# Cross-attention kernel: the batch mask as a 97th contraction row, three score banks and one value bank

**Profile.** One profiled execution on the slowest core, in us unless ns is written; L12 is line 12 of the kernel. 1 busy time (PEld: TensorE's weight loads), 2 busy tenths in 40 slices (PEclk: granted clock), 3 DMA queues, 4 the chain that ended last, 5 costly groups with the idle time before them and its releaser, 6 DMA issues.

```text
span 6218.2 us, 96197 instructions
## 1 busy us (share of the span) xinstructions
PE 5881.9 (95%) x30232; PEld 4692.5 (75%) x30234; DVE 3049.6 (49%) x5283; ACT 2280.6 (37%) x4200; POOL 1588.0 (26%) x2038
## 2 busy tenths in 40 slices
PE   7989599999998996999999999999999999999998
PEld 6879455555556885788888888888888888888887
DVE  4433588888886776222233333333333333234554
ACT  2222588888884443111133332332323322231111
POOL 0002566666663333322100000000000000002332
PEclk9999799999999997999999999999999999999999
DMA  3344322222223333452344434443444333344555
GB/s 139 132 158 125 86 68 69 67 70 72 69 68 116 135 128 112 148 197 101 123 142 142 138 138 142 145 152 125 138 142 142 135 135 135 114 142 172 206 203 198
DMA packets 312459, 803.52 MB, mean 129 GB/s; under 512 B 68608, under 2 KB 104096, under 8 KB 311616
## 3 DMA queue, kind: packets, MB, share of 16 engines
q1 hardware_dynamic: 188864, 385.95, 20.1%
q0 software_dynamic: 65776, 223.12, 10.9%
q10 hardware_dynamic: 57744, 193.49, 7.9%
HBM read 596.22 MB, written 231.37 MB: 133 GB/s over the span
## 4 chain that ended last, share of the span: by engine, by line
PE 60%; DVE 0%; issue 0%; ACT 0%; POOL 0%; DVEq 0%; POOLq 0%
PE e_gu L115 12%; PE e_gu L113 12%; PE e_gu L114 12%; PE e_y_ps L115 6%; PE e_y_ps L113 6%; PE e_y_ps L114 6%; PE e_xt_ps L1524 3%; PE e_at_ps L1562 1%; DVE e_y_out L1486 0%; DVE e_y_out L1477 0%; DVE e_xt_lo L128 0%; DVE e_at_lo L128 0%; DVE e_act L1496 0%; ACT e_act L1424 0%; ACT e_xt_hi L1393 0%
## 5 line engine op out<-in xcount | busy, mean ns | idle before, releaser
L1496 DVE TENSOR_TENSOR e_act<-e_act,e_gu 128x512 f32<-128x512 f32 x209 | 143.5, 687 | 1383.8 <-ACT e_act L1424 1383.8
L556 POOL TENSOR_SCALAR a_sm<-a_sm,a_rsum 128x512 f32<-128x512 f32 x1024 | 689.2, 692 | 424.2 <-DVE a_rsum L639 424.2
L633 DVE CUSTOM_DVE_ANT_0 a_sm<-a_s,a_bias 128x512 f32<-128x512 f32 x1024 | 698.4, 687 | 188.4 <-POOL a_bias L550 109.1
L586 ACT ACTIVATE a_sm<-a_sm,a_least 128x512 f32<-128x512 f32 x1024 | 727.0, 714 | 47.5 <-DVE a_least L633 47.5
L1424 ACT ACTIVATE e_act<-e_gu 128x512 f32<-128x512 f32 x209 | 124.7, 597 | 1645.0 <-PE e_gu L115 1645.0
L703 PE MATMUL a_tp<-a_ident,a_sm 128*128 128x128 f32 x4096 | 646.5, 282 | 40.5 <-POOL a_sm L556 38.7
L113 PE MATMUL e_y_ps<-e_w_hi,e_at_hi 128*128 128x512 f32 x1672 | 669.6, 400 | 7.3 <-DVE e_at_lo L128 7.3
L113 PE MATMUL e_gu<-e_w_hi,e_xt_hi 128*128 128x512 f32 x1712 | 675.8, 395 | 0.0
L115 PE MATMUL e_gu<-e_w_lo,e_xt_hi 128*128 128x512 f32 x1712 | 667.7, 390 | 0.0
L114 PE MATMUL e_gu<-e_w_hi,e_xt_lo 128*128 128x512 f32 x1712 | 667.0, 390 | 0.0
L115 PE MATMUL e_y_ps<-e_w_lo,e_at_hi 128*128 128x512 f32 x1672 | 653.7, 391 | 0.0
(11 more groups left out here) (211 smaller groups left out, 10691.9 us busy)
## 6 DMA issues: line engine op xcount, KB each, us to landing
opening_raw<-in_w SPq DMA_DIRECT2D x408, 512.0 KB, 4.8
y_rows<-e_y_out ACTq DMA_DIRECT2D x145, 512.0 KB, 2.6
a_qs<-q_parts SPq DMA_DIRECT2D x192, 256.0 KB, 4.4
q_parts<-q_q_out POOLq DMA_DIRECT2D x64, 512.0 KB, 2.9
opening_x<-h_rows POOLq DMA_DIRECT2D x64, 512.0 KB, 5.0
e_base<-base_rows ACTq DMA_DIRECT2D x64, 512.0 KB, 6.6
y_rows<-h_rows SPq DMA_DIRECT2D x48, 512.0 KB, 4.7
q_x_in<-in_x SPq DMA_DIRECT2D x32, 512.0 KB, 3.5
```

What stands on the lines that cost most here:

```text
L556: nc.gpsimd.tensor_scalar(sm[r][:, n, :], sm[r][:, n, :], rsum[:, r, n:n + 1], 1.0, ALU.mult, ALU.mult).then_inc(p_norm, 1)
L586: nc.scalar.activation(sm[r][:, n, :], sm[r][:, n, :], ACT.Exp, bias=least[:, r, n:n + 1], scale=-1.0, accum_out=total[:, r, n:n + 1]).the ...
L633: nc.vector.tensor_tensor_reduce(out=sm[r][:, n, :], in0=s1[n % 2][:, :], in1=bias[:, n, :], scale=-SCALE, scalar=3.0e38, op0=ALU.add, op1 ...
L1496: nc.vector.tensor_tensor(act_sb[:, :], act_sb[:, :], gu[:, 1, :], ALU.mult).then_inc(act_ready, 1)
```

**Old kernel.**

| What | Value |
| --- | --- |
| Time, median of 3 runs | 6222.78 us (6221.34 to 6227.78) |
| Profiled execution, its own time | 6220.16 us |
| Its span in the profile | 6218.2 us |
| PE busy | 5881.9 us (95%) |
| PEld busy | 4692.5 us (75%) |
| DVE busy | 3049.6 us (49%) |
| ACT busy | 2280.6 us (37%) |
| POOL busy | 1588.0 us (26%) |
| Attention stage, first score to last value copy | 642 to 1899 us of the span |

**Task.**

```python
q = (layernorm(x) @ Wq.T + bq)        # [8, 8 groups, 4 heads, 512, 32]
k = context @ Wk.T + bk               # [8, 8 groups, 512, 32]
v = context @ Wv.T + bv
scores = einsum('bgrqd,bgkd->bgrqk', q, k) / sqrt(32)
scores = where(mask_SxS2_bc0[q, k], -inf, scores)       # one 512 x 512 mask for all
scores = where(mask_BxS2_bk0[b, k], -inf, scores)       # one row of 512 keys per batch
w = softmax(scores)
x = x + tanh(g_xattn) * (einsum('bgrqk,bgkd->bgrqd', w, v).reshape(8, 512, 1024) @ Wo.T + bo)
x = x + tanh(g_ffn) * mixture_of_experts(x)             # 32 experts, 4 per token, and a shared one
```

**Modification.** The batch row of the mask, times -1e30, is made once while the keys are projected and kept in DRAM. In the attention it is loaded as a 97th row of the keys, against a 97th row of ones in the queries, so that the score matmul adds it. VectorE then adds only the shared mask tile, which never changes, and GpSimd builds no mask tiles in the attention. Scores go over three banks of PSUM and the values have one, which ScalarE copies out instead of VectorE. On VectorE a slot's order becomes reciprocal, right half, four masked tiles; on ScalarE four exponentials and then the left half.

```diff
@@ attention, tiles
-        D3 = 3 * HD
+        D3, ROWS = 3 * HD, 3 * HD + 1
+        BANK = [q % 3 for q in range(NQ - 1)] + [1]
+        REUSE = [next(d for d in range(1, NQ) if BANK[(q - d) % NQ] == BANK[q]) for q in range(NQ)]
-        qs = [t.sb(f"qs{s}", [D3, HPG, SEQ], F32R) for s in range(2)]
-        ks = [t.sb(f"ks{s}", [D3, SEQ], F32R) for s in range(2)]
+        qs = [t.sb(f"qs{s}", [ROWS, HPG, SEQ], F32R) for s in range(2)]
+        ks = [t.sb(f"ks{s}", [ROWS, SEQ], F32R) for s in range(2)]
-        s1 = [t.ps(f"s1_{s}", [P, SEQ]) for s in range(2)]
+        s1 = [t.ps(f"s1_{s}", [P, SEQ]) for s in range(3)]
-        pv = [t.ps(f"pv{s}", [P, SEQ]) for s in range(2)]
+        pv = t.ps("pv", [P, SEQ])
@@ sync: load
+                    batch = (quarter + slot // RING) // 2
+                    sp.dma_start(ks[slot % 2][D3:ROWS, :].bitcast(F32), mask_rows[bass.ds(batch, 1), :])\
+                        .then_inc(qk_in[slot % 2], 16)
@@ gpsimd
-                        if slot == RING - 1 and r == 0 and within(i + 1, STEPS):
-                            row_of_batch((quarter + 1) // 2, quarter * 2 + 4)
-                            for n in range(ST):
-                                pool.wait_ge(s1_least, i * NQ + (NQ - ST + n + 1))
-                                addend(n)
@@ scalar
+                def values_out(i, half, slot):
+                    act.wait_ge(pv_ready, i * ST + ST)
+                    after(act, o_stored[slot % 2], half * 16)
+                    carry(act, ticks)
+                    nc.scalar.copy(o_out[:, slot % 2, :], pv[:, :]).then_inc(pv_out, 1)
                     for r in range(HPG):
                         k, head = item(i, r, 2)
                         for n in range(ST):
-                            if n == 2:
-                                left_keys(i, r, slot)
                             if within(k, STEPS):
                                 exponentials(k, head, n)
-                        if r == 2 and within(i - 2, STEPS):
+                            if n == 1 and r == 0 and within(i - 2, STEPS):
+                                values_out(i - 2, quarter * 2 + (slot - 2) // 2, slot)
+                        left_keys(i, r, slot)
+                        if r == 1 and within(i - 2, STEPS):
                             store(i - 2, slot % 2)
@@ vector
-                    nc.vector.tensor_tensor_reduce(out=sm[r][:, n, :], in0=s1[n % 2][:, :], in1=bias[:, n, :],
+                    nc.vector.tensor_tensor_reduce(out=sm[r][:, n, :], in0=s1[BANK[r * ST + n]][:, :], in1=ms[:, n, :],
                     for r in range(HPG):
+                        k, head = item(i, r, 1)
+                        if within(k, STEPS):
+                            invert(k, head)
                         if r > 0:
                             right_keys(i, r - 1, slot)
                         elif within(i - 1, STEPS):
                             right_keys(i - 1, HPG - 1, slot + 1)
-                        if r == 0 and within(i - 2, STEPS):
-                            values_out(i - 2, quarter * 2 + (slot - 2) // 2, slot)
-                        if slot == RING - 1 and r == 1 and within(i + 1, STEPS):
-                            dve.wait_ge(bias_ready, quarter * ST + 2 * ST)
+                        k, head = item(i, r, 3)
                         for n in range(ST):
-                            k, head = item(i, r, 3)
                             if within(k, STEPS):
                                 masked(k, head, n)
-                            if n == 0:
-                                k, head = item(i, r, 1)
-                                if within(k, STEPS):
-                                    invert(k, head)
@@ tensor
-                    after(pe, s1_least, i * NQ + (r * ST + n - 1))
-                    nc.tensor.matmul(s1[n % 2][:, :], qs[slot % 2][:, r, n * P:(n + 1) * P], ks[slot % 2][:, :],
+                    q = r * ST + n
+                    after(pe, s1_least, i * NQ + (q + 1 - REUSE[q]))
+                    nc.tensor.matmul(s1[BANK[q]][:, :], qs[slot % 2][:, r, n * P:(n + 1) * P], ks[slot % 2][:, :],
                                      start=True, stop=True).then_inc(s1_ready, 1)
@@ tensor: values
-                        after(pe, pv_out, i - 1)
+                        after(pe, pv_out, i)
```

More of the change, by code:

```diff
@@ L315, in _, with project_keys @@
                 in_pairs(pe, BATCH, step)
-def project_keys(nc, ctx_t, context, bk_col, bv_row, k_parts, v_rows):
+def project_keys(nc, ctx_t, context, bk_col, bv_row, k_parts, v_rows, mask_b, mask_rows):
     with ExitStack() as ctx:
@@ L330, in project_keys @@
         bv = t.sb("bv", [P, KV], F32)
+        mask_raw = t.sb("mask_raw", [BATCH, SEQ], U8)
+        mask_row = t.sb("mask_row", [BATCH, SEQ], F32)
         k_out = t.sb("k_out", [P, 2, 2, SEQ], F32R)
@@ L339, in project_keys @@
         k_stored, v_stored = t.sems("k_stored", 2), t.sems("v_stored", 2)
+        mask_in, mask_ready, mask_stored = t.sem("mask_in"), t.sem("mask_ready"), t.sem("mask_stored")
         kv = k_parts.rearrange("(n p) h t -> n p h t", p=P)
@@ L350, in _ @@
                 sp.dma_start(c_in[1][:, :, :], cv[1]).then_inc(c_loaded[1], 16)
+                sp.dma_start(mask_raw[:, :], mask_b).then_inc(mask_in, 16)
                 with sp.Fori(1, BATCH // 2) as j:
@@ L358, in _ @@
             def _(pool):
+                pool.wait_ge(mask_in, 16)
+                nc.gpsimd.tensor_scalar(mask_row[:, :], mask_raw[:, :], MASKED, None, ALU.mult).then_inc(mask_ready, 1)
+                pool.wait_ge(mask_ready, 1)
+                pool.dma_start(mask_rows, mask_row[:, :]).then_inc(mask_stored, 16)
                 with pool.Fori(0, BATCH) as b:
@@ L366, in _ @@
                             .then_inc(v_stored[k % 2], 16)
+                pool.wait_ge(mask_stored, 16)
                 for m in range(MK):
@@ L445, in _, with attention @@
                 in_pairs(pe, BATCH, step)
-def attention(nc, q_parts, k_parts, v_rows, mask_s, mask_b, o_cols, wo_t, w):
+def attention(nc, q_parts, k_parts, v_rows, mask_s, mask_rows, o_cols, wo_t, w):
     with ExitStack() as ctx:
@@ L455, in attention @@
         NQ = HPG * ST
-        D3 = 3 * HD
+        D3, ROWS = 3 * HD, 3 * HD + 1
+        BANK = [q % 3 for q in range(NQ - 1)] + [1]
+        REUSE = [next(d for d in range(1, NQ) if BANK[(q - d) % NQ] == BANK[q]) for q in range(NQ)]
         ident = t.sb("ident", [P, P], F32)
-        qs = [t.sb(f"qs{s}", [D3, HPG, SEQ], F32R) for s in range(2)]
-        ks = [t.sb(f"ks{s}", [D3, SEQ], F32R) for s in range(2)]
+        qs = [t.sb(f"qs{s}", [ROWS, HPG, SEQ], F32R) for s in range(2)]
+        ks = [t.sb(f"ks{s}", [ROWS, SEQ], F32R) for s in range(2)]
         vs = [t.sb(f"vs{s}", [P, ST, HD], F32) for s in range(RING)]
         ms = t.sb("ms", [P, ST, SEQ], BF16)
-        mb_raw = t.sb("mb_raw", [P, BATCH, SEQ], U8)
-        mb = t.sb("mb", [P, SEQ], BF16)
-        bias = t.sb("bias", [P, ST, SEQ], BF16)
         sm = [t.sb(f"sm{s}", [P, ST, SEQ], F32) for s in range(RING)]
@@ L472, in attention @@
         ms_raw = o_out[:, :, :].rearrange("p o t -> p (o t)").bitcast(U8)
-        s1 = [t.ps(f"s1_{s}", [P, SEQ]) for s in range(2)]
+        s1 = [t.ps(f"s1_{s}", [P, SEQ]) for s in range(3)]
         tp = [t.ps(f"tp{s}", [P, 2, SEQ]) for s in range(2)]
-        pv = [t.ps(f"pv{s}", [P, SEQ]) for s in range(2)]
-        s_id, s_mask, mb_in = t.sem("ident"), t.sem("mask"), t.sem("mb_in")
-        s_addend, mb_ready, bias_ready = t.sem("addend"), t.sem("mb_ready"), t.sem("bias_ready")
+        pv = t.ps("pv", [P, SEQ])
+        s_id, s_mask, s_addend, s_ones = t.sem("ident"), t.sem("mask"), t.sem("addend"), t.sem("ones")
         qk_in, v_in = t.sems("qk_in", 2), t.sems("v_in", RING)
@@ L503, in _, with load @@
                              mask_s.rearrange("(k p) t -> p k t", p=P)).then_inc(s_mask, 16)
-                sp.dma_start(mb_raw[:, :, :].rearrange("p b t -> p (b t)"),
-                             mask_b.rearrange("b t -> (b t)").partition_broadcast(P)).then_inc(mb_in, 16)
-                def load(i, slot):
+                def load(i, quarter, slot):
                     after(sp, s1_ready, (i - 1) * NQ)
@@ L523, in _ @@
                 for i in range(2):
-                    load(i, i)
+                    load(i, 0, i)
                     load_values(i, i)
@@ L528, in step @@
                     if within(i + 2, STEPS):
-                        load(i + 2, slot + 2)
+                        load(i + 2, quarter, slot + 2)
                         load_values(i + 2, slot + 2)
@@ L538, in _ @@
                 make_identity(nc, pool, ident, s_id)
[L539 to L550, removed]
                 def normalise(i, r):
@@ L557, in normalise @@
                                                 ALU.mult).then_inc(p_norm, 1)
-                row_of_batch(0, 2)
-                pool.wait_ge(s_addend, 1)
-                for n in range(ST):
```

(34 more changed lines are left out.)

**Predicted.** The attention stage, with VectorE nearly always busy in regular steps, was taken to pass its savings to the whole. 112 (rebuilds) + 3 (start) + 32 (shorter steps) = 147 us off 6222.78 gives about 6076 us, range 6045 to 6110.

**Effect.** Faster: a run takes 3.1% less time than it did.

The changed kernel takes 6029.06 us (6028.63 to 6035.16, 4 runs) against 6223.45 us for the kernel before on the same chip, a ratio of 0.9688 with a 95% interval of 0.9675 to 0.970: 194 us less. The prediction was 6076 us with a range of 6045 to 6110 us.

What follows compares the result with a forecast made beforehand.

Steps and rivals of the forecast that it cites:

- The rebuild of the mask tiles: Attention, every fourth step: removing fifteen rebuilds at 7.5 us saves 112 us, plus 3 us for the one at the start.
- the mean over 13 steps: Attention before the change: 18.77 us a step, against 16.90 us without a rebuild; the 1.87 us difference gave 7.5 us a rebuild.
- The cost of a rebuild: Attention, every fourth step: 7.5 us, a VectorE wait of 6.17 us for GpSimd and the pipeline's refilling behind it.
- The failed step: Regular attention step: 16.4 us instead of 16.90 us, 0.5 us less, or 32 us over 64 steps.
- the first steps: Start of the attention, where ScalarE and GpSimd also split the output weights: these steps keep their time.
- near 4.1 us a slot: Attention slot on TensorE and VectorE after the change: both come out near 4.1 us.
- ScalarE's 4.05 us: Attention slot on ScalarE: 3.87 us of exponentials and left half, plus a quarter of the value copy; 16.2 us a step.
- The case for a slower kernel: Attention: ScalarE's late left half delays TensorE's transposes, 256 slots grow 1.2 us, about 6230 us; chance of slower 0.03.
- The 97th row: Score matmul in attention: the extra row costs nothing, its small load covered by loads made a step ahead.

**Why the prediction was right in direction and too small in size.**

**The rebuild of the mask tiles was sized well, and it is the larger part.** The forecast took 7.5 us for a rebuild, fifteen times, and 3 us at the start: 115 us. With the mask row alone put into the kernel before, and everything else as it was, the kernel took 6105.66 us against 6229.6 us, 124 us less by the medians; in the traces the last value copy came 119.0 us earlier, of 192.8 us for the whole change. Every fourth step fell from about 24.9 to 17.1 us, the others stayed at 16.91 us. The parts are 2.6 us at the start, 6.4 us for the first rebuild and 7.9 us for each of the other fourteen. The 7.5 us came out low because the mean over 13 steps was taken four times, as if it held 3.25 rebuilds; it held three, and (244.0 - 13 x 16.90) / 3 is 8.1 us. A turn of the loop, which stays, costs 0.2 us of that.

**The cost of a rebuild was more than its wait, as forecast, and a slower clock is part of the rest.** VectorE waited 6.17 us for GpSimd, but the step was 8.0 us longer in the mean. The windows of the kernel before around one rebuild (busy us of PE, PEld, DVE, ACT and POOL with instruction counts, granted clock, DMA share, GB/s):

```profile
976.00:984.00 8.00, 2.48 (x18) 1.21 (x10) 1.83 (x4) 4.30 (x11) 6.68 (x8) 0.91 0.58 131
984.00:992.00 8.00, 7.77 (x38) 4.98 (x38) 5.56 (x18) 2.65 (x6) 3.86 (x6) 0.67 0.00 0
992.00:1000.00 8.00, 7.50 (x51) 4.43 (x50) 7.67 (x18) 7.37 (x18) 4.50 (x8) 1.00 0.08 33
```

TensorE's first score behind the rebuild:

```profile
984.23 0.79 PE L692 MATMUL a_s<-a_ks,a_qs 96*128 96x512 f32 x1 [5.75 <-DVE a_least L633]
```

After TensorE had stood still for 5.75 us, its granted clock over the next 8 us was 0.67, a mix of its two levels (1.2 and 2.4 GHz), and the first score took 0.79 us instead of 0.49 us. VectorE then waited 0.36, 0.58 and 1.28 us for scores. With the mask row alone the granted clock from 984 to 992 us is 1.00. How the rest divides between the clock and the refilling of the pipeline was not measured. The Trainium skill ("TensorE: Matmul & The Clock Gate", section "What's actually happening") says that the slower clock is the default and that activity lifts it, and the trace agrees: in the changed kernel, without the stand, the granted clock is 1.00 from 800 us to the end of the stage, where it was 0.95 to 0.96 before.

**The failed step is the size of the regular step: 16.4 us were forecast, from 16.90 us, and the mean over four steps came to 15.84 us, turn of the loop included.** From the mask row alone to the whole change the mean step fell from 16.96 us to 15.84 us, 1.1 us and not 0.5 us. Over 64 steps that is 72 us where 32 us were counted, and the end of the stage moved by 1778.8 - 1705.1 = 73.7 us. Those 73.7 us are 65.2 us behind the fourth value copy and 8.5 us ahead of it, in the first steps, which the forecast had said would keep their time. This term holds about 40 of the 47 us that the forecast fell short.

It was wrong because overlaps, and for two engines probably waits, were taken for work. The forecast gave TensorE and VectorE "near 4.1 us a slot" without a sum; the slots of the kernel before, 4.02 to 4.46 us, hold waits of the two for each other, and their own work is 3.89 and 3.65 us. ScalarE's 4.05 us was a sum of shown durations, four times 0.714, 1.013 and a quarter of 0.7 us. But an instruction starts before the shown end of the one in front of it. In the changed kernel ScalarE's exponentials start 0.71 us apart, the exponential behind a left half of 1.01 us starts 0.89 us later, and that behind a value copy of 0.59 us starts 0.46 us later: 3.73 us a slot, 15.39 us a step. The trace of the kernel before already had these distances, 0.71 and 0.91 us. VectorE, where scores lay ready, shows its own slot at 663.45 - 659.80 = 3.65 us:

```profile
659.80 1.20 DVE L641 COPY a_pt<-a_tp 128x1024 f32<-128x1024 f32 x1
660.91 0.68 DVE L629 CUSTOM_DVE_ANT_0 a_sm<-a_s,a_ms 128x512 f32<-128x512 f32 x1
...
661.52 0.69 DVE L629 CUSTOM_DVE_ANT_0 a_sm<-a_s,a_ms 128x512 f32<-128x512 f32 x1
...
663.36 0.17 DVE L635 RECIPROCAL a_rsum<-a_total 128x4 f32<-128x4 f32 x1
663.45 1.19 DVE L641 COPY a_pt<-a_tp 128x1024 f32<-128x1024 f32 x1
```

The Trainium skill ("Perfetto Trace Analysis", section "DVE / Act Engine Instruction (TENSOR_ADD, Activation, etc)") says that the window which the profiler reports for these two engines ends only when the write is acknowledged, later than the engine could start to read for the next instruction. The trace agrees: 0.69 us shown, 0.61 us from start to start.

**What sets the pace now is ScalarE with the turn of its loop, and TensorE's own work is close behind.** ScalarE's chain has no gap but the turn, and three steps of 15.39 us and one of 17.2 us are the 63.4 us of four steps. TensorE, at 3.89 us a slot, needs somewhat less: it waits for ScalarE behind the turn, in a slot of 4.4 to 4.6 us. Where ScalarE's loop was run over 16 steps (6025.91 us), that slot took 3.9 us, four steps took 62.8 us, and now TensorE held ScalarE back. So TensorE's limit lies only 0.6 us in four steps below the pace.

**No one of the three smaller parts (the third score bank, the value copy on ScalarE, the two orders) makes the 1.1 us; each is needed.** Taken out of the changed kernel one at a time: with two score banks instead of three the kernel took 6059.75 us (27 us more by the ratios), because the third score of a slot waited for VectorE to come back from the right half; with the value copies on VectorE 6052.87 us (17 us more), because TensorE's slot with the copy took 4.46 us; with both old orders 6070.92 us (37 us more). That makes 81 us against the 74 us they bring together, which is not apart within intervals of about 10 us to either side of each. None was put alone on top of the mask row. The forecast had named the first two and given the orders no price.

**The case for a slower kernel was not what happened, and its mechanism shows only small.** It was that ScalarE, with the left half behind all four exponentials, releases TensorE late. TensorE waits for the left half about 0.5 us once in four steps, at the turn of ScalarE's loop. The danger was another: with ScalarE's order alone put back, its left half again between the second and the third exponential, the kernel took 6119.89 us, 86 us above the changed kernel by the ratios. VectorE's reciprocal, now first in the slot, then waited for late exponentials, 38.5 us between 960 and 1500 us against 3.4 us in the changed kernel.

**The 97th row was free, as forecast.** The median score matmul takes 487 ns against 494 ns with 96 rows, its weight load 189 ns against 186 ns. TensorE waits for the load of the row once, at the start, 14.8 us where it waited 15.4 us for the queries before. The Trainium skill ("TensorE: Matmul & The Clock Gate", section "LDWEIGHTS (loading the stationary operand)") says that a weight load goes by columns and not by the contraction, and the trace agrees within 3 ns.

**What to carry to other kernels.**

The floor of an engine in a pipeline is read from starts, not from durations: take the distance from one instruction to the next in a stretch where nothing waits, and sum those; shown durations, and slots taken whole from a stretch where engines wait for each other, both make it too high. An addend that changes with the outer loop can ride as one more contraction row of a matmul that has rows to spare, and what that saves is the stall of its rebuild together with the slower clock behind it. Orders on two engines that hand work to each other are best tested as a pair too: here one of them put back alone cost 86 us by the ratios, both together 37 us.

**What the runs showed that had not been expected.**

- The turn of the loop stops ScalarE for 1.7 us. Once it has no slack, TensorE feels it: one slot behind the turn takes 4.4 to 4.6 us instead of 3.9 us, every four steps. With VectorE copying the values, where ScalarE has slack, the turn costs a step 0.2 us. A loop of 16 steps took 8.1 us off the stage in the trace, while its ratio of 0.9676 (0.966 to 0.9692) is not clear of 0.9688.
- Put back alone, ScalarE's old order cost more than twice what both old orders cost together.
- The first steps hold a gain of their own: the fourth value copy starts at 787.3 us before, at 778.3 us with the mask row alone, and at 769.8 us after the whole change. Why the last 8.5 us come off wasn't isolated; the granted clock between 642 and 800 us is low in all three (0.80, 0.83 and 0.84).
- The single value bank is not free there: in the first steps TensorE waits three times, 17.8 us in all, for ScalarE to copy the values out. With the copies on VectorE these waits are gone, but the fourth value copy comes at 768.9 us, only 0.9 us earlier. Two value banks weren't tried with the other changes.
- VectorE's order alone, with ScalarE's new one, wasn't tried, so the 37 us of the two orders are not divided.
